# Turning feed-forward tokens with VectorE block transposes and DMA, and negated maxima with identity products, in a fused attention and feed-forward kernel

### What does this kernel compute?

```python
def _layernorm(x, axis=-1, eps=1e-05):
    m = jnp.mean(x, axis=axis, keepdims=True)
    v = jnp.var(x, axis=axis, keepdims=True)
    return (x - m) / jnp.sqrt(v + eps)

def _L0_attn_ref(x, gamma, beta, w_qkv):
    ...
    xn = (x - mu) * jax.lax.rsqrt(var + LN_EPS) * gamma + beta
    qkv = jnp.einsum('bne,fe->bnf', xn, w_qkv)
    q, k, v = jnp.split(qkv, 3, axis=-1)
    ...
    q = to_heads(q) * d ** (-0.5)
    ...
    sim = jnp.einsum('bhqd,bhkd->bhqk', q, k)
    causal_mask = jnp.triu(jnp.ones((n, n), dtype=bool), k=1)
    sim = jnp.where(causal_mask, neg, sim)
    attn = jax.nn.softmax(sim, axis=-1)
    out = jnp.einsum('bhqk,bhkd->bhqd', attn, v)
    return out.transpose(0, 2, 1, 3).reshape(b, n, h * d)

def _L0_ffn_ref(x, w1_w, w1_s, w2_w, w2_s, h1_w, h1_s, h2_w, h2_s, w3_w, w3_s):
    ...
    h = jax.nn.silu(_tlin(x, w1_w, w1_s)) * _tlin(x, w2_w, w2_s)
    h = jax.nn.gelu(_tlin(h, h1_w, h1_s), approximate=False)
    h = jax.nn.gelu(_tlin(h, h2_w, h2_s), approximate=False)
    return _tlin(h, w3_w, w3_s)

x = _layernorm(x + _L0_attn_ref(...), axis=-1)
x = _layernorm(x + _L0_ffn_ref(...), axis=-1)
```

### What does the change do?

In the feed-forward part the eight TensorE transposes of each of tiles 1 to 7 are gone, with the copy of the normalised tokens in `y` that they read. VectorE normalises the tokens in place after unit 5 and turns them in blocks of 32x32 into `turned`; 32 transfers issued by SyncE, each of 32 partitions and pieces of 128 bytes, put the blocks in place in `x1_rows`. ScalarE and VectorE split `x1_rows`, from SBUF and no longer from PSUM, after unit 14. In attention the four transposes of the maxima of a block (fp32) become matmuls of `mneg` with an identity in fp32r, which VectorE copies at the start, ahead of `ones`; TensorE waits for that copy too.

```diff
+BLOCK = 32
+NORM_AT, SPLIT_AT = 5, 14
...
+        ident_r = sb("ident_r", [P, P], fp32r)
...
             def constants():
                 dve.memset(ACC[:, :], 0.0).then_inc(acc_zero, 1)
                 dve.wait_ge(consts, 2)
+                dve.tensor_copy(ident_r[:, :], ident[:, :]).then_inc(ones_done, 1)
...
                 ring_free("maxT", B)
                 pe.wait_ge(mneg_done, B + 1)
                 for i in range(TI):
-                    last = pe.transpose(ring_bank("maxT", B)[:, P * i:P * (i + 1)], mneg[:, i, :].bitcast(fp32),
-                                        ident[:, :])
+                    last = pe.matmul(ring_bank("maxT", B)[:, P * i:P * (i + 1)], mneg[:, i, :], ident_r[:, :],
+                                     start=True, stop=True)
                 last.then_inc(mt_ready, 1)
...
             pe.wait_ge(consts, 2)
-            pe.wait_ge(ones_done, 2)
+            pe.wait_ge(ones_done, 3)
...
+        turned = sb("turned", [P, TI * E])
+        x1_rows = sb("x1_rows", [P, EC, QB])
+        NT = P // BLOCK
...
+        def moved(T):
+            return 16 * EC * NT * NT * T
...
             @block.sync
             def _(sp):
+                def move(T):
+
+                    sp.wait_ge(x1_turned, T)
+                    if T >= 2:
+                        sp.wait_ge(x1t_lo, EC * (T - 1))
+                    source = turned[:, :].rearrange("a (i f r q) -> a r i f q", i=TI, f=EC, r=NT)
+                    target = x1_rows[:, :, :].rearrange("a f (i c q) -> a c i f q", i=TI, c=NT)
+                    for c in range(NT):
+                        for r in range(NT):
+                            for f in range(EC):
+                                sp.dma_start(target[BLOCK * r:BLOCK * (r + 1), c, :, f, :],
+                                             source[BLOCK * c:BLOCK * (c + 1), r, :, f, :]).then_inc(x1_moved, 16)
+
+                move(1)
                 for T in range(NB - 1):
                     sp.wait_ge(o_done, T + 1)
                     sp.dma_start(out_v[T, :, :, :], y[:, :, :]).then_inc(stored, 16)
+                    if T + 2 < NB:
+                        move(T + 2)
...
                 def copy_x1T(T):
                     for f in range(EC):
-                        act.wait_ge(x1t_ready, EC * (T - 1) + f + 1)
-                        act.activation(x1T[:, 0, f, :], TB[f][:, :], ACT.Copy).then_inc(x1t_hi, 1)
+                        act.wait_ge(x1_moved, moved(T))
+                        act.activation(x1T[:, 0, f, :], x1_rows[:, f, :], ACT.Copy).then_inc(x1t_hi, 1)
...
-                    if T < NB - 1:
-                        copy_x1T(T + 1)
+                        if n == SPLIT_AT and T < NB - 1:
+                            copy_x1T(T + 1)
...
                 def x1_normalise(T):
 
                     dve.wait_ge(x1_std, T)
-                    if T >= 2:
-                        dve.wait_ge(stored, 16 * (T - 1))
                     dve.reciprocal(rstd[:, :, :], std[:, :, :]).then_inc(x1_rstd, 1)
                     dve.wait_ge(x1_rstd, T)
-                    for i in range(TI):
-                        dve.tensor_scalar(y[:, i, :], tokens(T)[i], mv[:, i, 0:1], rstd[:, i, :],
-                                          ALU.subtract, ALU.mult).then_inc(x1_done, 1)
                     for i in range(TI):
                         own = tokens(T)[i]
                         dve.tensor_scalar(own, own, mv[:, i, 0:1], rstd[:, i, :],
                                           ALU.subtract, ALU.mult).then_inc(x1_kept, 1)
+                    dve.wait_ge(x1_kept, TI * (T + 1))
+                    if T >= 2:
+                        dve.wait_ge(x1_moved, moved(T - 1))
+                    dve.transpose(turned[:, :], xres[:, TI * T:TI * (T + 1), :].rearrange("p i e -> p (i e)"))\
+                       .then_inc(x1_turned, 1)
...
-                        if n == 9 and T < NB - 1:
+                        if n == NORM_AT and T < NB - 1:
                             x1_normalise(T + 1)
-                    if T < NB - 1:
-                        x1T_low(T + 1)
+                        if n == SPLIT_AT and T < NB - 1:
+                            x1T_low(T + 1)
...
-                def transpose_x1(T):
-                    pe.wait_ge(x1_done, TI * T)
-                    for f in range(EC):
-                        for i in range(TI):
-                            last = pe.transpose(TB[f][:, P * i:P * (i + 1)], y[:, i, P * f:P * (f + 1)], ident[:, :])
-                        last.then_inc(x1t_ready, 1)
...
-                    if T < NB - 1:
-                        transpose_x1(T + 1)
                     pe.wait_ge(gelu_done, 2 * FC * T + FC + TI + 2)
```

More of the change, by code:

```diff
@@ L1167, in feed_forward_exact @@
         NR, NTMP = 6, 4
-        RING, TB = banks[0:NR], banks[6:8]
+        RING = banks[0:NR]
         UNITS = 3 * FC
@@ L1192, in feed_forward_exact @@
         x1_rstd = sem("x1_rstd")
-        x1_done = sem("x1_done")
         x1_kept = sem("x1_kept")
-        x1t_ready = sem("x1t_ready")
+        x1_turned = sem("x1_turned")
+        x1_moved = sem("x1_moved")
         x1t_hi = sem("x1t_hi")
@@ L1322, in x1T_low @@
                         dve.wait_ge(x1t_hi, EC * (T - 1) + f + 1)
-                        dve.tensor_tensor(x1T[:, 1, f, :], TB[f][:, :], x1T[:, 0, f, :].bitcast(fp32), ALU.subtract)\
+                        dve.tensor_tensor(x1T[:, 1, f, :], x1_rows[:, f, :], x1T[:, 0, f, :].bitcast(fp32), ALU.subtract)\
                            .then_inc(x1t_lo, 1)
```

### Where does the old version spend its time?

The page is one execution under the profiler, slowest core; times in us unless marked ns, Lnnn a source line. Parts: engine busy times, 40 slices in busy tenths (PEclk is TensorE's granted clock), DMA queues, the critical chain, the costliest instruction groups (busy, mean ns, idle before and its releaser), DMA issues. The chain is left out here.

```text
span 2288.6 us, 40244 instructions
## 1 busy us (share of the span) xinstructions
PE 2263.8 (99%) x15394; PEld 1402.5 (61%) x15394; DVE 1739.0 (76%) x3768; ACT 1629.3 (71%) x3087; POOL 200.9 (9%) x237
## 2 busy tenths in 40 slices
PE   8999999999999999999999999999999999999998
PEld 4555555555555556555555555554588888888887
DVE  8898998888999897888989898996435444554543
ACT  4677888899999898989988899999723323332332
POOL 3211100011000102000010211001100000000000
PEclk9999999999999999999999999999999999999999
DMA  3110001100000200000020000205500000000000
GB/s 101 32 26 16 5 20 40 38 20 20 20 20 1 58 20 20 19 20 19 1 56 19 20 20 19 77 1 189 161 2 10 1 10 10 10 1 10 10 1 19
DMA packets 40035, 66.48 MB, mean 29 GB/s; under 512 B 9376, under 2 KB 19488, under 8 KB 38432
## 3 DMA queue, kind: packets, MB, share of 16 engines
q1 hardware_dynamic: 35136, 52.35, 8.2%
q0 software_dynamic: 4704, 11.53, 1.7%
HBM read 28.20 MB, written 4.19 MB: 14 GB/s over the span
## 5 line engine op out<-in xcount | busy, mean ns | idle before, releaser
L720 ACT ACTIVATE PR<-bank 128x512 f32<-128x512 f32 (+1 forms) x2176 | 1094.0, 593 | 71.2 <-PE bank L1067 67.8
L810 DVE TENSOR_REDUCE pm<-bank 128x1 f32<-128x512 f32 x1422 | 921.0, 685 | 130.9 <-PE bank L1041 112.0
L1084 PE MATMUL bank<-PR,V 128*17 128x512 f32 (+3 forms) x4608 | 553.3, 562 | 0.3 <-POOL PR L618 0.3
L1466 PE MATMUL bank<-e_hid,e_h_sb 128*128 128x512 f32 x2048 | 466.2, 390 | 0.0
L1062 PE MATMUL bank<-MR,ones 64*128 64x512 f32 (+3 forms) x2304 | 458.8, 385 | 0.9 <-DVE pm L810 0.3
L1466 PEld LDWEIGHTS bank<-e_hid,e_h_sb 128*128 128x128 f32 x2048 | 384.0, 188 | 80.9 <-DVE e_hid L1329 1.5
L1281 ACT ACTIVATE e_tmp<-bank,scales 128x512 f32<-128x512 f32 x128 | 88.3, 690 | 330.2 <-PE bank L1466 330.0
L1062 PEld LDWEIGHTS bank<-MR,ones 64*128 64x128 f32 x2304 | 235.0, 185 | 77.4 <-ACT PR L720 41.3
L813 DVE CUSTOM_DVE_ANT_0 bank<-bank,below 128x256 f32<-128x256 f32 (+3 forms) x512 | 240.2, 514 | 34.5 <-PE bank L1041 33.0
L705 ACT ACTIVATE mx_sb<-bank 128x512 f32<-128x512 f32 x370 | 221.3, 598 | 60.4 <-PE bank L1041 54.5
L805 DVE TENSOR_REDUCE pm<-mx_sb 128x1 f32<-128x512 f32 x370 | 250.3, 677 | 1.0 <-ACT mx_sb L705 0.8
(11 more groups left out here) (139 smaller groups left out, 1736.4 us busy)
## 6 DMA issues: line engine op xcount, KB each, us to landing
xnT<-in_h_dram SPq DMA_DIRECT2D x8, 1024.0 KB, 4.9
KA<-qk_hi SPq DMA_DIRECT2D x88, 64.0 KB, 2.2
KA<-qk_lo SPq DMA_DIRECT2D x88, 64.0 KB, 2.2
QX<-qk_hi SPq DMA_DIRECT2D x80, 64.0 KB, 2.2
QX<-qk_lo SPq DMA_DIRECT2D x80, 64.0 KB, 2.2
xres<-in_x_dram SPq DMA_DIRECT2D x8, 512.0 KB, 8.1
e_h_sb<-in_h_dram POOLq DMA_DIRECT2D x2, 2048.0 KB, 11.1
e_h_sb<-in_h_dram POOLq DMA_DIRECT2D x1, 4096.0 KB, 23.6
```

The costliest lines, as they stand in the source:

```text
L720: act.activation(PR[:, s % NPB, h, off:QB], ring_bank("score", s, h)[:, off:QB], ACT.Exp).then_inc(exp_done, 1)
L810: dve.reduce_max(pm[:, B % 2, i, a, p, 1 + c:2 + c], bank[:, :], AX.X).then_inc(mx_done, 1)
L1084: last = pe.matmul(ACC[32 * h:32 * h + VW, q:QB], V[:, v_tile(B, tile), GH * (B // NJ % 2) + h, :], PR[:, s % NPB, h, at:at + QB - q], sta ...
L1466: last = pe.matmul(RING[(4 + n) % NR][:, :], w[:, c, P * o:P * (o + 1)], hid[:, (T + layer) % 2, part, c, :], start=(c == 0 and part == 0) ...
```

### What were the times without the change?

| | before |
|---|---|
| median of 3 runs | 2289.11 us (2288.85 to 2290.13) |
| the profiled execution's own time | 2290.18 us |
| its span in the trace | 2288.6 us |
| mean granted TensorE clock | 0.997 |
| TensorE matmul busy | 2263.8 us (99%) |
| TensorE weight load busy | 1402.5 us (61%) |
| VectorE busy | 1739.0 us (76%) |
| ScalarE busy | 1629.3 us (71%) |
| GpSimd busy | 200.9 us (9%) |
| chain that ended last, by engine | PE 28%, DVE 0%, ACT 0% |
| queue of SyncE: packets, MB, share of 16 engines | 35136, 52.35, 8.2% |

### What was expected?

TensorE, busy for 99% of the span, was taken to bound the kernel. Terms of -5.5 (token transposes), 0 (maxima products) and +0.2 (identity copy) summed to -5.3 us, thus 2283.8 us, range 2281.8 to 2286.5.

### Faster or slower?

Change in run time: -0.23%.

The changed kernel takes 2284.57 us (median of 16 runs, 2283.50 to 2285.54), the kernel before 2289.69 us in runs beside them: a ratio of 0.9977, 95% interval 0.9971 to 0.9984. That is 5.1 us or 0.23% faster; the forecast was 2283.8 us.

A forecast was written before the change was run, and what follows sets the result against it.

The forecast's parts named there:

- seven groups of transposes at 0.79 us make 5.5 us: Feed-forward tiles, ahead of the last projection: removing seven groups of eight transposes takes 5.5 us off TensorE's stream.
- the maxima's products cost as much as the transposes, within 1.5 us either way: Attention, 32 groups: four transposes take 0.50 us, four products at most 0.51; counted as nothing, within 1.5 us.
- the identity copy at the start costs 0.2 us: Kernel start: the copy stands ahead of what starts the first matmuls; counted as 0.2 us lost.
- The bound of 0.4 us: Kernel start: the identity copy costs at most 0.4 us, the time of a four times larger cast.
- the way over VectorE and DMA is done in time, with 5 us over: Feed-forward tiles: 27 us available; 32 transfers issue in 20 us at 0.62 each and land in about 2.
- The way to be slower that was named: Feed-forward: issues of 1.3 us arrive 17 us late, TensorE waits some 10 us per tile; about 2355 us, chance one in eight.
- the main sum: Whole kernel: -5.5 for token transposes, 0 for maxima products, +0.2 for the identity copy, giving -5.3 us.

### Why was the prediction right, and which of its terms were mis-sized?

**Main cause: the eight token transposes of each feed-forward tile are gone from TensorE's stream, 0.89 us a tile, 6.2 us in seven tiles; the identity products in attention give about 1 us back. 6.2 - 1 = 5.2 us; 5.1 were measured, from 2289.69 to 2284.57 us.** TensorE was busy for 99% of the span before, so what leaves its stream leaves the time. With the transposes taken out and nothing in their place a tile takes 80.11 us, and with the whole change 80.10, against 80.99 before: the removal is all of the gain. The feed-forward half of the change alone took 2282.97 us against 2289.73 (interval of the ratio 0.9960 to 0.9982), the attention half alone 2290.67 (0.9996 to 1.0014).

**Step: seven groups of transposes at 0.79 us make 5.5 us.** The mechanism held, the term was 0.7 us too small. It was read from the first start of the group to the first start of the next. With every group done twice the second eight added 0.87 us, so 0.11 us is the price of one, and the last projection had carried 0.07 of it: 7.54 us with transposes ahead, 7.47 without. The period of a tile shows the whole price, 0.89.

**Step: the maxima's products cost as much as the transposes, within 1.5 us either way.** Nearly so for the four instructions themselves (with each group done twice, the second four products add 0.446 us and the second four transposes 0.435), and the loss lies inside the 1.5 us. But attention became about 1 us longer: 1606.33 us in the mean of three traces with the products, 1605.45 in three without. By the starts of what follows, the group behind, fp32 transposes of sums, went from 0.53 to 0.55 us in all 30 blocks where it stands there, 0.7 us together. The products' own groups took 0.6 us more, of which 0.36 is the first block (0.80 against 0.44). Of these 1.3 us the length of attention shows 0.9. The instructions of one line, of the kernel before and of the one after, show what differs:

```profile
L1049 PEld LDWEIGHTS bank<-ident,mneg x128: 137/141/146, 30.3 to 1559.1; 128*128 128x128 f32 x128
L1049 PE MATMUL bank<-ident,mneg x128: 272/273/334, 30.8 to 1559.2; 128*128 128x128 f32 x128
```

```profile
L1053 PEld LDWEIGHTS bank<-ident_r,mneg x128: 186/191/192, 29.5 to 1559.5; 128*128 128x128 f32 x128
L1053 PE MATMUL bank<-ident_r,mneg x128: 272/276/622, 29.5 to 1559.6; 128*128 128x128 f32 x128
```

The columns are minimum/median/maximum in ns. The matmul is as long, 273 and 276, but its weight load takes 191 ns and not 141. That this is what delays the fp32 loads behind is argued, not shown. The Trainium skill, "Perfetto Trace Analysis", section "Transposes", asks that a logical transpose be done by the transpose operation and not by a standard matmul; the length of attention agrees, by about 1 us for 128 tiles.

**Step: the identity copy at the start costs 0.2 us.** It cost 0.07: the first warm-up matmul started at 4.00 us and not at 3.93. The bound of 0.4 us, taken from a larger cast, did not hold for the copy itself, which took 0.62 us. The small cost was therefore luck: the copy put VectorE's next reductions 0.54 us back, but the last of the two copies that fill `ones` ended only 0.08 us later (at 3.90 and not 3.83 us), as its own record is 0.95 us long and not 1.20. Why it is shorter is not shown.

**Step: the way over VectorE and DMA is done in time, with 5 us over.** Right. Issues were 0.67 us where 0.62 was taken from the 64 KB transfers, landing 1.2 us where 2 was taken; the tokens were there 4.2 us ahead of need. VectorE's work after hidden unit 5 (the normalisation of the output, that of the next tokens in place, and the block transpose) ended in time for unit 7 to be cast without delay. The way to be slower that was named, late transfers that stop ScalarE and then TensorE, is what happens as soon as the start is late: with the turning after unit 9 instead of unit 5 the kernel took 2304.46 us in one run, and over seven tiles ScalarE waited 59.2 us and TensorE 14.7. In the tile looked at, ScalarE's 8.84 us of lateness cost TensorE a wait of 2.48: 6.4 us were hidden behind the last projection, where the prediction took some 5 of at most 7.6. Its premise, an issue of 1.3 us for such pieces, did not come true: 0.67.

That 2283.8 came so near to 2284.57 is luck in part. The two errors of the main sum, 0.7 us too little gain in the tiles and about 1 us of loss in attention put at nothing, nearly cancelled: 5.3 us were forecast and 5.1 measured. The other 0.6 us of the distance are the time that the sum was taken from, 2289.11 us, the median of three runs, where sixteen gave 2289.69.

### What carries over to other kernels?

On an engine that is busy for 99% of the span, price an instruction group by the period of the loop around it, and not from its start to the start of the next: the group behind can carry a tenth of its cost. Doing the group twice gave the same price in the feed-forward tiles (0.87 against 0.89 us), but in attention the doubled groups grew by 14 us and the time of the part by 12 to 13. Work moved off that engine is free as long as its chain ends before the consumer needs it, so find the earliest point at which it can start; here four units earlier were worth 20 us. Of a change in two halves try each alone: without its attention half this one took 2282.97 us and not 2284.57.

### What did the runs show of the hardware that was not expected?

The ten warm-up matmuls at the start took between 5.9 and 7.5 us in different executions, with equal code: the first transposes behind them started at 9.75, 9.84, 9.99, 10.16, 10.37, 10.94, 10.96 and 11.34 us in eight traces, while the records give a granted clock of 1.00 (2.4 GHz) throughout. So a single profiled span is uncertain by 1.6 us from that alone. The two first profiles differ by 5.7 us in their spans, of which 0.8 is this, and not the change. What makes them vary is not shown.

Short waits of TensorE cost more than themselves. In the kernel that turned the tokens later, windows of 1 us (us, busy time and count of each engine, granted clock, DMA share, GB/s) after the wait of 2.48 us read:

```profile
1798.00:1799.00 1.00, 1.00 (x7) 0.92 (x7) 1.00 (x4) 0.00 (x0) 0.00 (x0) 0.79 0.00 0
1799.00:1800.00 1.00, 1.00 (x4) 0.71 (x3) 0.39 (x2) 0.00 (x0) 0.00 (x0) 0.50 0.00 0
1800.00:1801.00 1.00, 1.00 (x4) 0.81 (x3) 0.00 (x0) 0.00 (x0) 0.00 (x0) 0.50 0.00 0
1801.00:1802.00 1.00, 1.00 (x3) 0.79 (x3) 0.00 (x0) 0.11 (x1) 0.00 (x0) 0.51 0.00 0
1802.00:1803.00 1.00, 1.00 (x6) 0.80 (x5) 0.39 (x1) 0.58 (x1) 0.00 (x0) 1.00 0.00 0
```

The granted clock fell to 0.50 (1.2 GHz) for some 3 us, and the gated products took 16.28 us and not 14.69. It fell so in two of seven tiles, behind waits of 2.48 and of 1.86 us; behind five others of 1.90 to 2.29 us it stayed at its upper level, and in the changed kernel, where no such wait stands in these tiles, it did not fall in any of them. These two falls are 3.2 us of that kernel's 20. The seven waits are 14.7, and the projections in which they stand grew by 16.6, 1.9 more than the waits: with the falls that is 19.8 of the 19.9 us lost.
